# Spline layers of a graph network: product tiles one step later, statistics on ScalarE, a ring of four dense loads, weights fetched in layer 0

**Trace summary.** How to read it: one execution, slowest core, us unless ns; L and a number is a source line. 1 busy time by engine, 2 the same in 40 slices (tenths; PEclk the granted TensorE clock), 3 DMA queues, 4 the chain that set the end, 5 groups by cost and what they waited for, 6 DMA issues and landing times. The chain is left out here.

```text
span 4560.9 us, 48313 instructions
## 1 busy us (share of the span) xinstructions
PE 2839.7 (62%) x12009; PEld 1683.3 (37%) x12009; DVE 3024.6 (66%) x7349; ACT 1498.5 (33%) x3259; POOL 2652.8 (58%) x2658
## 2 busy tenths in 40 slices
PE   1655454545467764777647777456488778677753
PEld 0444442222223233232333333333244444356643
DVE  2767675666689998999878888656344344467521
ACT  1555553333322222333223332223244344323221
POOL 4788876777711126555566656756455355477476
PEclk9655665677789998999989999655599788889877
DMA  7333332444422212444224442599696566589300
GB/s 187 54 50 49 47 50 46 101 106 102 100 70 64 68 50 38 66 67 66 50 39 71 71 68 49 42 63 63 64 86 80 54 72 80 53 37 37 17 11 10
DMA packets 371110, 284.97 MB, mean 62 GB/s; under 512 B 127330, under 2 KB 369924, under 8 KB 370151
## 3 DMA queue, kind: packets, MB, share of 16 engines
q0 software_dynamic: 92896, 35.52, 26.5%
q1 hardware_dynamic: 275678, 229.23, 17.5%
q10 hardware_dynamic: 2264, 17.12, 1.1%
HBM read 165.54 MB, written 132.81 MB: 65 GB/s over the span
## 5 line engine op out<-in xcount | busy, mean ns | idle before, releaser
L202 POOL DMA_INDIRECT gx<-runs,ptrI x800 | 759.7, 950 | 498.1 <-issue 215.5
L1143 PE MATMUL py<-Wl,TT 128*128 128x512 f32 x1200 | 625.7, 625 | 30.0 <-DVE prod L1233 30.0
L1090 POOL TENSOR_TENSOR zv<-zv,yz 128x500 f32<-128x500 f32 x150 | 186.9, 1246 | 613.5 <-DVE zv L1220 491.0
L189 POOL DMA_INDIRECT gx<-runs,ptrI x400 | 383.5, 959 | 140.7 <-issue 94.1
L1233 DVE TENSOR_TENSOR prod<-py,cf 128x512 f32<-128x512 f32 x600 | 409.2, 682 | 22.8 <-PE py L1143 19.3
L1242 DVE TENSOR_REDUCE msg<-prod 128x32 f32<-128x512 f32 x600 | 408.0, 680 | 20.5
L681 POOL DMA_INDIRECT table<-av,ai x200 | 324.7, 1623 | 113.2 <-issue 57.3
L1143 PEld LDWEIGHTS py<-Wl,TT 128*128 128x128 f32 x1200 | 206.5, 201 | 238.9 <-ACT TT L1177 95.2
L1177 ACT COPY TT<-ptt 128x512 f32<-128x512 f32 x150 | 87.9, 586 | 538.5 <-PE ptt L1134 538.5
L297 POOL DMA_INDIRECT HDW<-in_x,inI x200 | 205.4, 1027 | 92.2 <-issue 60.1
L2032 POOL DMA_INDIRECT out_x<-ot,outI x200 | 194.7, 974 | 104.7 <-ACT ot L2087 55.6
(11 more groups left out here) (390 smaller groups left out, 7468.0 us busy)
## 6 DMA issues: line engine op xcount, KB each, us to landing
yz<-yf SPq DMA_DIRECT2D x150, 250.0 KB, 2.9
yf<-zv SPq DMA_DIRECT2D x150, 250.0 KB, 2.4
runs<-ag SPq DMA_DIRECT2D x300, 64.0 KB, 1.7
gx<-runs,ptrI POOLq DMA_INDIRECT x1200, 5.9
row<-srcflat SPq DMA_DIRECT2D x200, 64.0 KB
xi<-xsd SPq DMA_DIRECT2D x100, 128.0 KB, 11.1
table<-in_x ACTq DMA_DIRECT2D x1, 12500.0 KB, 44.2
tb<-table SPq DMA_DIRECT2D x50, 250.0 KB
```

The costliest lines, as they stand in the source:

```text
L189: e.indirect_dma_start(dst[:, k, q, :], None, src, index_column(table, i, q)).then_inc(s[f"got{k}"], 16)
L202: e.indirect_dma_start(dst[:, r, q, :], None, src, index_column(table, i, q)).then_inc(s[f"got{r}"], 16)
L1090: e.tensor_tensor(zv[:, k], zv[:, k], yz[:, k], ALU.add).then_inc(s["zy"], 1)
L1143: e.matmul(py[bank[q]][:, :], TT[:, k, q, :], Wl[:, :, :], start=True, stop=True).then_inc(s["y"], 1)
```

**Starting point.**

| | us |
|---|---|
| time, median of 3 (lowest, highest) | 4595.85 (4595.06, 4601.27) |
| the profiled execution: its own time, its span | 4562.76, 4560.9 |
| busy PE, DVE, ACT, POOL | 2839.7, 3024.6, 1498.5, 2652.8 |
| layer 1: first `spread` to `bn_aggr` | 1282.50 to 1673.12 |
| layer 2: first `layer` to `bn_aggr` | 1798.44 to 2243.05 |
| layer 3: first `layer` to `bn_aggr` | 2369.00 to 2796.82 |
| 1285 to 1700 (415 us): PE, DVE, ACT, POOL busy | 311.28, 391.78, 97.35, 73.97 |
| 1800 to 2240 (440 us): the same | 324.88, 397.45, 134.47, 245.88 |
| 2350 to 2810 (460 us): the same | 329.60, 382.87, 138.19, 255.77 |
| copy of the weights (`Wl`), 3 times: one, waits of ScalarE for their load in all | 1.06, 47.2 |

**Task.**

```python
def _sconv(x, src, dst, basis, wi, W, R, b):      # called for layers 1, 2, 3
    z = jnp.einsum('nc,kco->nko', x, W)           # W: 64 kernels of 32 x 32
    for s in range(basis.shape[1]):               # 8 corners
        msg = msg + basis[:, s, None] * z[src, wi[:, s]]
    agg = jax.ops.segment_sum(msg, dst, num_segments=n)
    agg = agg / jnp.clip(cnt, 1.0)[:, None]
    return agg + x @ R + b
x = _bn(_leaky(_sconv(patch_embs, ..., W1, R1, b1)) + patch_embs, g1, be1)
x = _bn(_leaky(_sconv(x, ..., W2, R2, b2)) + x, g2, be2)
x = _bn(_sconv(x, ..., W3, R3, b3) + x, g3, be3)
```

**Modification.** Products and sums of the tiles move from lag 1 to lag 2 and the orders of all lists change. States go straight into `HS`. Statistics become two ScalarE sums (value and square), in place of `bn_stats`. In layer 1 the leaky step becomes two ScalarE activations and a second GpSimd addition. Dense loads have a ring of four, with stores issued four steps later. The weights of all layers are loaded and rearranged in layer 0. `msg` has two buffers. Some tiles now lie in memory of `HDW`, `MSG` and the early tables.

```diff
@@ spline @@
-        Wk, Wl = sb(c, "Wk", [P, 16, F]), sb(c, "Wl", [P, F, 16])
+        Wl = g["Wl"][:, l - 1]
...
-        TT, prod, msg = sb(c, "TT", [P, 2, Q, P]), sb(c, "prod", [P, 2, F, 16]), sb(c, "msg", [P, Q, F])
-        yz, zv = sb(c, "yz", [P, 2, NB]), sb(c, "zv", [P, 2, NB])
+        TT, prod, msg = sb(c, "TT", [P, 2, Q, P]), sb(c, "prod", [P, 2, F, 16]), sb(c, "msg", [P, 2, Q, F])
+        yz, zv = sb(c, "yz", [P, RING, NB]), sb(c, "zv", [P, 2, NB])
 # gpsimd
             def dense(i, k, j):
-                after(e, s["zl"] if l < 3 else s["zv"], i + 1)
-                e.tensor_tensor(zv[:, k], zv[:, k], yz[:, k], ALU.add).then_inc(s["zy"], 1)
+                after(e, s["zl"] if l == 2 else s["zv"], i + 1)
+                if l == 1:
+                    e.tensor_tensor(zs[:, k], zs[:, k], yz[:, i % RING], ALU.add).then_inc(s["zl"], 1)
+                    e.wait_ge(s["zl"], i + 1)
+                    e.tensor_tensor(zv[:, k], zv[:, k], zs[:, k], ALU.add).then_inc(s["zy"], 1)
+                    return
+                e.tensor_tensor(zv[:, k], zv[:, k], yz[:, i % RING], ALU.add).then_inc(s["zy"], 1)
 # sync
-            for k2 in range(KS):
-                e.dma_start(Wk[32 * k2:32 * k2 + 32], Ws[16 * k2:16 * k2 + 16].rearrange("k c o -> c k o")).then_inc(s["w"], 16)
...
-                after(e, s["zy"], i - 1)
+                after(e, s["zy"], i - RING + 1)
...
-            staged(e, (0, load), (1, store))
+            staged(e, (0, load), (RING, store))
 # tensor
-                e.transpose(pt[:, :], hs[:, :], ident).then_inc(s["t1"], 1)
+                e.transpose(pt[:, :], at(HS, i), ident).then_inc(s["t1"], 1)
...
-            tile = [(1, product(q)) for q in range(Q)]
-            staged(e, tile[0], (2, messages), *([(0, sources)] if l > 1 else []), tile[1], tile[2], (0, rows), tile[3], (0, columns),
-                   (0, dense))
+            tile = [(2, product(q)) for q in range(Q)]
+            staged(e, tile[0], tile[1], (3, messages), tile[2], (1, rows), tile[3], (1, columns), *([(0, sources)] if l > 1 else []), (0, dense))
 # scalar
             def states(i, k, j):
                 after(e, s["ey"], i + 1)
-                after(e, s["t1"], i)
-                after(e, s["hsd"], i)
-                e.activation(hs[:, :], lk[:, :], ACT.Identity, bias=C, scale=A).then_inc(s["hs"], 1)
+                e.activation(at(HS, i), lk[:, :], ACT.Identity, bias=C, scale=A).then_inc(s["hs"], 1)
...
-                e.activation(zv[:, k], pz[:, :], ACT.Identity, bias=V[f"b{l}"]).then_inc(s["zv"], 1)
-            staged(e, *([(1, layer), (1, states)] if l > 1 else []), (1, columns), (0, norm), (1, dense))
+                if l == 1:
+                    after(e, s["zy"], i - 1)
+                    e.activation(zs[:, k], pz[:, :], ACT.Relu, bias=parts[:, 1:2], scale=1.0 - SLOPE)
+                    e.activation(zv[:, k], pz[:, :], ACT.Identity, bias=parts[:, 0:1], scale=SLOPE).then_inc(s["zv"], 1)
+                else:
+                    e.activation(zv[:, k], pz[:, :], ACT.Identity, bias=V[f"b{l}"]).then_inc(s["zv"], 1)
+
+            def statistics(i, k, j):
+                after(e, s["zy"], i + 1)
+                after(e, s["st"], i)
+                e.activation(seen[:, 0], zv[:, k], ACT.Identity, accum_out=g["stats"][:, i, 0:1])
+                e.activation(seen[:, 1], zv[:, k], ACT.Square, accum_out=g["stats"][:, i, 1:2]).then_inc(s["st"], 1)
+
+            staged(e, (0, norm), (2, statistics), (1, columns), *([(0, layer)] if l > 1 else []), (0, dense), *([(0, states)] if l > 1 else []))
 # vector
-            def states(i, k, j):
...
-            def statistics(i, k, j):
...
-            by, total = [(1, product(q)) for q in range(Q)], [(1, reduction(q)) for q in range(Q)]
+            by, total = [(2, product(q)) for q in range(Q)], [(2, reduction(q)) for q in range(Q)]
             if l > 1:
-                staged(e, *([(1, leaky)] if l < 3 else []), by[0], total[0], (0, layer), by[1], (0, residual), total[1], by[2], (0, states),
-                       (2, write), (0, spread), total[2], (0, factors), (1, statistics), by[3], total[3])
+                staged(e, by[0], total[0], by[1], total[1], (1, spread), by[2], total[2], *([(1, leaky)] if l < 3 else []), by[3], (0, layer), total[3],
+                       (0, residual), (3, write), (1, factors))
             else:
-                staged(e, (1, leaky), (0, states), by[0], total[0], by[1], (2, write), total[1],
-                       by[2], (0, spread), total[2], (0, factors), (1, statistics), by[3], total[3])
+                staged(e, by[0], total[0], by[1], total[1], (1, spread), by[2], total[2], by[3], total[3], (3, write), (1, factors))
...
-            e.bn_aggr(g["agg"][:, 0:2], g["stats"][:, :, :].rearrange("p b (t c) -> p (b t) c", c=3)).then_inc(s["ag"], 1)
+            e.tensor_reduce(g["agg"][:, 0:2], g["stats"][:, :, :].rearrange("p b c -> p c b"), AX.X, ALU.add).then_inc(s["ag"], 1)
+            e.wait_ge(s["ag"], 1)
+            e.tensor_scalar(g["agg"][:, 0:2], g["agg"][:, 0:2], float(Q) / N, None, ALU.mult)
@@ layer0 @@
+                if i == 4:      # sync: 12 loads
+                    for l in range(3):
+                        for k2 in range(KS):
+                            e.dma_start(g["Wk"][32 * k2:32 * k2 + 32, l], g["a"][f"W{l + 1}"][16 * k2:16 * k2 + 16].rearrange("k c o -> c k o")).then_inc(s["ws"], 16)
...
+            def spline_weights(i, k, j):    # scalar, lag 1
+                if i == BLOCKS // 2:
+                    e.wait_ge(s["ws"], 16 * 3 * KS)
+                    for l in range(3):
+                        e.copy(g["Wl"][:, l], g["Wk"][:, l].rearrange("p k f -> p f k"))
```

More of the change, by code:

```diff
@@ L321, in setup @@
         hb = sb(c, "hb", [HR, 2, 2], I32)
-        rf = sb(c, "rf", [HR, 5, 2, P])
+        rf = g["HDW"][0:HR, 28:33].rearrange("p b w c -> p (b w c)").rearrange("p (n h c) -> p n h c", n=5, h=2)
         fb = sb(c, "fb", [HR, 2, 2, P], BF16)
         real = sb(c, "real", [HR, 2, P])
-        p3r = sb(c, "p3r", [HR, 2, 3 * P])
+        p3r = g["HDW"][0:HR, 34:37].rearrange("p b w c -> p (b w c)").rearrange("p (h c) -> p h c", h=2)
         et = sb(c, "et", [P, ROWS])
@@ L611, in layer0 @@
     with ExitStack() as c:
-        s = sems(c, nc, "l0", "const bsame blast perm vec wcd same g hit cp pk base bk sent row0 row1 att0 att1 " + ln_sems("e")
+        s = sems(c, nc, "l0", "const bsame blast perm vec wcd same g hit cp pk ws base bk sent row0 row1 att0 att1 " + ln_sems("e")
                  + " xt gau g2 g3 ex m mw hi r1 mid lo sc eq cb ld0 ld ld2 ld3 addi sum av pad")
@@ L621, in layer0 @@
         x, sq, sd, h, m = (sb(c, n, [P, P]) for n in ("x", "sq", "sd", "h", "m"))
-        att, gq, gs = sb(c, "att", [P, 2, P, 3]), sb(c, "gq", [P, 3, P]), sb(c, "gs", [P, P])
+        att = g["HDW"][:, 30:33].rearrange("p b w c -> p (b w c)").rearrange("p (k c d) -> p k c d", k=2, d=3)
+        gq, gs = sb(c, "gq", [P, 3, P]), sb(c, "gs", [P, P])
         picked, found = sb(c, "picked", [P, Q, P]), sb(c, "found", [P, Q, PART])
@@ L626, in layer0 @@
         mw3 = sb(c, "mw3", [P, Q, 3, F], BF16)
-        junk, sc, cb, ld = sb(c, "junk", [P, Q, P]), sb(c, "sc", [P, Q]), sb(c, "cb", [P, 2, Q]), sb(c, "ld", [P, Q])
+        junk = g["HDW"][:, 28:30].rearrange("p b w c -> p (b w) c")
+        sc, cb, ld = sb(c, "sc", [P, Q]), sb(c, "cb", [P, 2, Q]), sb(c, "ld", [P, Q])
         av, ai = sb(c, "av", [P, 2, Q, F]), sb(c, "ai", [P, 2, Q], I32)
@@ L781, in _ @@
                    (3, found_rows[2]), (3, found_rows[3]),
+                   (1, spline_weights),
                    (1, gaussian),
@@ L898, in place @@
         xe, sqe, sde, he = sb(c, "xe", [P, 2, 2 * P]), sb(c, "sqe", [P, 2 * P]), sb(c, "sde", [P, 2, 2 * P]), sb(c, "he", [P, 2 * P])
-        xz, sqz, sdz, hz = sb(c, "xz", [P, 2, NB]), sb(c, "sqz", [P, NB]), sb(c, "sdz", [P, 2, NB]), sb(c, "hz", [P, 2, NB])
+        xz, sqz, sdz, hz = sb(c, "xz", [P, 2, NB]), sb(c, "sqz", [P, NB]), sb(c, "sdz", [P, 2, NB]), g["MSG"][:, 0:2 * NB].rearrange("p (k c) -> p k c", k=2)
         tab = g["table"][0:N, :].rearrange("(q b p n) w -> b p q (n w)", q=Q, b=BLOCKS, p=NP)
@@ L1066, in spline @@
     with ExitStack() as c:
-        s = sems(c, nc, f"sp{l}", "w wp " + GATHER + " yi0 yi1 yo0 yo1 ex ev lk ey hs hsd t1 t4 cf tt ttc y prod red m mw "
+        s = sems(c, nc, f"sp{l}", GATHER + " yi0 yi1 yi2 yi3 yo0 yo1 ex ev lk ey hs zs t1 t4 cf tt ttc y prod red m mw "
                  "zh zr zv zl zy st ag")
@@ L1073, in spline @@
         pm, pz = psum(c, "pm", [P, P]), psum(c, "pz", [P, NB])
-        Wk, Wl = sb(c, "Wk", [P, 16, F]), sb(c, "Wl", [P, F, 16])
-        gx = sb(c, "gx", [P, 2, Q, F])
-        v, lk, hs = sb(c, "v", [P, P]), sb(c, "lk", [P, P]), sb(c, "hs", [P, P])
+        Wl = g["Wl"][:, l - 1]
+        if l > 1:
+            gx, v, lk = sb(c, "gx", [P, 2, Q, F]), sb(c, "v", [P, P]), sb(c, "lk", [P, P])
+        if l == 1:
```

(59 more changed lines are left out.)

**After the run.** Run time went down by 1.2%.

The changed kernel took 4544.75 us (median of 4, 4537.08 to 4549.3), the kernel before beside it 4598.56 us (4595.06 to 4603.87). The ratio is 0.9876 (0.9855 to 0.9898): 54 us less, clear of noise, but half of the 110 us that were forecast, and above the range of 4440 to 4535 us. It is also less than the 2% from which a change is called faster here; as "the same" it had been given a chance of 0.02.

What follows compares the result with a forecast made beforehand. VectorE was to bound layer 1 (TensorE nearly), VectorE's work and the chain from spread layer 3, the leaky-gather loop layer 2. Terms -54 - 65 + 5 - 4 + 8 gave about -110 us: 4486 us, between 4440 and 4535.

Steps and rivals of the forecast that it cites:

- Layer 1 gains 50 to 55 us: Layer 1: VectorE loses leaky step, states copy and statistics; a block falls from 7.60 to some 6.5 us over 50 blocks.
- Layer 2 gives back what it saves and loses 5 us: Layer 2: the later leaky step gives back the shorter VectorE work; no gain expected, rather 5 us lost.
- The loop: Layer 2: leaky, GpSimd's add, four gathers, their landing, v, layer step; 10.93 us from leaky start to layer step binds.
- the strongest way to slower: Late leaky step stretches layer 2's loop to 10.3 us a block (80 us more); TensorE's queue holds layers 1 and 3; 4620 us.
- Layer 3 gains 65 us at 7.2 us a block: Layer 3: dense bias moved ahead frees GpSimd's add from ScalarE, gathers start early; a block falls from 8.55 to 7.2 us.
- Weights loaded early save 4 us at the start of layer 1: Start of layer 1: earlier weights were to save 4 us.
- The second lag costs 8 us in filling and draining: All three spline layers: the second lag was to cost 2 to 3 us per layer, entered as +8 us.

**Why the prediction was wrong.**

The main cause of the small gain is layer 2, which got slower by 36 to 54 us (480.2 and 498.3 us, from 444.6) where the two others gained 95 to 97 us together. The changed kernel places VectorE's leaky step behind the third sum of the block. GpSimd's addition waits for it, the four gathers stand behind the addition, and the layer step waits for them. With only that step put back at the head of the list, layer 2 took 372.9 us and the kernel 0.9627 of the time before, instead of 0.9876 and 0.9869.

- *Layer 1 gains 50 to 55 us, since three instructions leave VectorE.* Right: 56.7 us, 6.57 us a block where 6.5 were said. VectorE ended each block, and the other engines had room (TensorE, the next one, was busy for 261 of 310 us). The forecast took 7.60 us for every block before and said that VectorE never rests; it waited 5.6 us for the dense bias between 1300 and 1640 us, 14 of 49 blocks took longer, up to 8.44 us, and the mean was 7.73.
- *Layer 2 gives back what it saves and loses 5 us.* This is the step that failed. The loop was named, and it binds, but its length was taken over from the kernel before. There a turn over two blocks is 17.22 us: 10.93 us from the leaky step to the layer step and 6.29 us from there (2027.68) to the leaky step that starts the next turn (2033.97). In the changed kernel it is 12.90 + 7.66 = 20.56 us, 10.3 us a block. This stretched loop stood in the text only as the strongest way to slower. How the 5 us follow from its offsets, the layer step 1.3 us behind the leaky step instead of 2.67, it did not say: taken for every block, they give 10.93 - 1.3 = 9.63 us against 10.93 - 2.67 = 8.26, some 68 us over 50 blocks.
- *The parts of the longer turn.* Of the 1.97 us added between the leaky step and the layer step, 1.48 are the landing: from the end of the last gather's issue (2109.59) to TensorE's use (2113.98) it is 4.39 us, and in the old loop it was 2.91. The other 0.5 us lies between TensorE's first matmul (2113.98, at a granted clock of 0.50) and the layer step: 1.66 us, and 1.14 before. The way back grew by 1.4 us, and in it VectorE stood 1.44 us before a product that TensorE feeds (2118.67), with the clock at 0.50 until about 2119. In the block next to it, at full clock, the same way (2103.92 to 2110.84) took 6.92 us, although GpSimd's addition held the layer step in it for 0.67 us. That the clock is the reason was not isolated.
- *The order of load and store* was no term of the sum at all. It lengthened the gathers' landing from 3.9 to 5.0 us (medians; 4.7 on another chip), and with it the loop. With the store ahead again and nothing else changed, layer 2 fell by 24 to 42 us to 456.5 us, 7 us from the 450 us that were forecast: this is most of what the term for layer 2 missed. With the leaky step first, the same edit changed nothing (372.7 and 372.9 us).
- *Layer 3 gains 65 us at 7.2 us a block, since GpSimd's addition no longer waits for ScalarE and the gathers start early.* The direction and the shrunken wait for v were right (20.3 us before, 4.3 us after, from 2370 to 2620 us), the size was not: 38 to 40 us, 7.55 us a block in the quiet stretches and 7.68 on average. GpSimd's addition still waited for ScalarE, 1.4 us a block where it had waited 2.3. And the reordering put VectorE's factors step (0.20 us alone) beside that addition, which held it to 0.90 us in most blocks, 25 us in all. With that step moved behind `spread`, layer 3 took 344.9 us, 6.73 us a block.
- *Weights loaded early save 4 us at the start of layer 1.* They did not: the first `spread` began at 1283.5 us, and at 1282.5 before. The change also moves the transpose of the states (`rows`) one step later, so TensorE does it (1283.05) behind the first dense product (1281.22), which waits for ScalarE's norm (1280.37) and that for the first dense load.
- *The second lag costs 8 us in filling and draining.* This was not separated. In layer 1 the first two blocks lie 10.91 us apart, the later ones 6.57.
- *4486 us, at most 4535.* The time was 4544.75. The terms that missed are layer 2 (49 us too good in the profile) and layer 3 (27 us too good). The range left no room for the failure that the text itself had named.

On the factors step: the Trainium skill, SBUF — State Buffer, section "SBUF: two separate sides", says that a VectorE operation with two inputs in SBUF and a GpSimd operation that reads SBUF exclude each other for a whole instruction. This trace agrees: factors, with both inputs in SBUF, took 0.90 us beside the addition and 0.20 us away from it, and the scan with an input in PSUM was not held.

**What to carry to other kernels.**

When work is moved off the busiest engine, look for the step on it that releases another engine's queue, and try that step first: here its place alone decided over 107 to 125 us, more than the 95 to 97 us that the two other layers gained. A loop that crosses several engines is to be summed with its waits as they will be after the change, the order of transfers on every queue included; here a longer wait also came with a lower clock behind it. If the text itself can name a longer loop, the range has to hold it. A shorter transfer or operation pays only where its loop binds, as the order of load and store showed: 24 to 42 us in one order of the list, nothing in the other.

**What the runs showed of the hardware.**

- A load of 250 KB issued ahead of a store of 250 KB, where it was the other way round, lengthened the landing of gathers on another queue from a median of 3.9 to 5.0 us, and gave it back when the order was turned (3.9), with the number of bytes unchanged. The four runs with the load first had medians of 4.4 to 5.0 us, the three with the store first 3.8 or 3.9.
- TensorE, idle for 3.66 us behind full clock, was granted 0.71 and then 0.50 of it (1.2 in place of 2.4 GHz), and was at 0.88 again within 6 us of resuming and at 1.00 in the next microsecond. The 128x500 product took 1.87 us in that stretch and 1.00 us outside it. Over the stretch from 1760 to 2100 us the granted clock was 0.88 in the changed kernel and 1.00 with the leaky step first.
- GpSimd's additions ran 1.24 to 1.25 us while they held VectorE, be it the factors step (0.90 us for 0.20) or the layer step (0.95 us for 0.28). With the factors step moved away, VectorE's residual step (0.28 us) met the addition instead, and it was the addition that took 1.36 us.
